# A 16-batch early-fusion network on one core: Phi scaled in the last attention's end, the down biases and cleared sums moved among the rough logits, more unread products in the fronts, the tree weights awaited at first use

**Profile.** How to read it: one execution, slowest core, us unless ns; L and a number is a source line. 1 busy time by engine, 2 the same in 40 slices (tenths; PEclk the granted TensorE clock), 3 DMA queues, 4 the chain that set the end, 5 groups by cost and what they waited for, 6 DMA issues and landing times. The chain is left out here.

```text
span 2561.2 us, 52598 instructions
## 1 busy us (share of the span) xinstructions
PE 2327.5 (91%) x18199; PEld 2047.2 (80%) x18199; DVE 1322.8 (52%) x3939; ACT 870.8 (34%) x2148; POOL 517.4 (20%) x616
## 2 busy tenths in 40 slices
PE   9968999997994899997999879999787999999997
PEld 9957999996873789996888667777557888888986
DVE  3663333335997211113888635655577264472744
ACT  2411222224881233332333213433344343342430
POOL 1223322322432444431222110000021010010100
PEclk9979999998995899999999867999889999999999
DMA  3124455611102686662000000000002633527265
GB/s 117 29 64 134 143 163 156 181 53 45 51 25 63 198 239 207 205 177 59 20 19 1 10 4 6 7 7 9 12 15 63 178 95 103 167 56 201 73 160 157
DMA packets 234545, 235.02 MB, mean 92 GB/s; under 512 B 29736, under 2 KB 214942, under 8 KB 234270
## 3 DMA queue, kind: packets, MB, share of 16 engines
q1 hardware_dynamic: 220638, 203.56, 28.5%
q0 software_dynamic: 11520, 27.54, 3.4%
q10 hardware_dynamic: 2240, 1.99, 0.3%
HBM read 277.77 MB, written 35.45 MB: 122 GB/s over the span
## 5 line engine op out<-in xcount | busy, mean ns | idle before, releaser
L572 PE MATMUL f_pg<-f_vxT,f_w 128*128 128x128 f32 x2112 | 260.7, 278 | 3.1 <-DVE f_vxT L642 3.1
L572 PEld LDWEIGHTS f_pg<-f_vxT,f_w 128*128 128x128 f32 x2112 | 256.1, 195 | 4.6 <-DVE f_vxT L642 4.6
L584 PE MATMUL f_po<-f_wd,f_hid 128*128 128x192 f32 x1440 | 254.3, 326 | 1.2 <-DVE f_vout L668 0.7
L584 PEld LDWEIGHTS f_po<-f_wd,f_hid 128*128 128x128 f32 x1440 | 231.2, 190 | 2.0 <-issue 1.7
L545 POOL DMA_INDIRECT f_answers<-f_vout,f_to_row x120 | 118.5, 987 | 422.8 <-DVE f_vout L666 250.6
L653 DVE TENSOR_TENSOR f_hid<-f_silu,f_pg 128x128 f32<-128x128 f32 x336 | 81.8, 284 | 207.1 <-ACT f_silu L621 191.8
L621 ACT ACTIVATE f_silu<-f_pg 128x128 f32<-128x128 f32 x336 | 78.5, 277 | 292.5 <-PE f_pg L578 272.7
L626 ACT ACTIVATE f_hid<-f_pg,f_b 128x128 f32<-128x128 f32 x384 | 106.3, 375 | 196.0 <-PE f_pg L578 196.0
L578 PE MATMUL f_pg<-f_vxT,f_wr 64*128 64x128 f32 x2112 | 151.1, 285 | 0.0
L2565 POOL TENSOR_TENSOR s_small<-s_small,s_half 128x2 f32<-128x2 f32 x64 | 44.4, 693 | 504.6 <-DVE s_small L2892 504.6
L578 PEld LDWEIGHTS f_pg<-f_vxT,f_wr 64*128 64x128 f32 x2112 | 128.0, 188 | 14.7 <-issue 0.4
(11 more groups left out here) (412 smaller groups left out, 4854.0 us busy)
## 6 DMA issues: line engine op xcount, KB each, us to landing
f_wd<-in_L_ffn_W SPq DMA_DIRECT2D x64, 576.0 KB
f_wd<-in_L_ffn_WdT SPq DMA_DIRECT2D x56, 576.0 KB
f_w<-in_L_ffn_W SPq DMA_DIRECT2D x64, 384.0 KB
f_w<-in_L_ffn_WgT SPq DMA_DIRECT2D x56, 384.0 KB
f_w<-in_L_ffn_WuT SPq DMA_DIRECT2D x56, 384.0 KB
s_w<-in_w SPq DMA_DIRECT2D x64, 288.0 KB, 3.7
f_wr<-in_L_ffn_W SPq DMA_DIRECT2D x128, 96.0 KB
s_w<-in_w SPq DMA_DIRECT2D x64, 192.0 KB, 4.2
```

The source lines that it names most:

```text
L572: pe.matmul(pg[j][:, a * ROWS:(a + 1) * ROWS], lift[a][r][:, j * 128:j * 128 + 128], xT[r][:, 0, :], start=(a == 0), stop=False, skip_grou ...
L584: last = pe.matmul(po[:, 0:D], hid[r][:, j, :], wd[r][:, j, :], start=(at == 0), stop=(at == FC - 1))
```

**Starting point.**

- median of 3 runs: 2569.57 us (2563.82 to 2569.94)
- the profiled execution: 2563.13 us, span 2561.2 us
- PE busy: 2327.5 us (91%)
- PE weight loads busy: 2047.2 us (80%)
- DVE busy: 1322.8 us (52%)
- ACT busy: 870.8 us (34%)
- POOL busy: 517.4 us (20%)
- mean granted TensorE clock: 0.942
- `attention2`, walk, `attention3`, slots: start at 1163, 1458, 1469, 1854 us

**Reference program.**

```python
h = h + L2_attn(layernorm(h))        # attention2
logits = einsum('bsd,nd->bsn', layernorm(h), weights_in)      # tree_logits
coeff  = gelu(logit of each node on the token's path)         # walk_tree
h = h + einsum('bsn,nd->bsd', coeff, weights_out)             # added in attention3
q, k, v = layernorm(h) @ w_qkv;  attn = softmax(q @ k * SCALE)
h = h + (attn @ v) @ w_proj + b_proj                          # attention3
x = layernorm(h)
phi_n = phi * rsqrt(sum(phi**2, over the 64 experts) + 1e-6)  # once per launch
logits = einsum('bmd,npd->bmnp', x, phi_n)
D = softmax(logits over tokens);  C = softmax(logits over slots)
Xs = einsum('bmd,bmnp->bnpd', x, D)
Ys = gelu(layernorm(Xs) * g + b @ w1 + b1) @ w2 + b2          # b2: the down biases
Y  = einsum('bsd,bms->bmd', Ys, C);  h = h + Y
```

**Patch.**

1. `attention3`: the products and sums of Phi move from the ends of steps 0 and 1 to the ends of steps 14 (square), 15 (sum) and 16 (scaling, n == B); POOL's power moves behind its sixteenth root.
2. `attention3`, front: ACT's Exp and its table go to `walk_tree`, behind the GELU; ACT waits for the memsets only before it keeps k, v and q. PE's fills are 3, 4, 8 and 2 for 2, 3, 2 and 8, and `tree_sums(1)` stands behind the turn of rows[0]; PE's wait for `biased` 2 is gone.
3. `attention3`, step 0: 5, 8, 8 and 8 fills behind the four rounds of scores.
4. `walk_tree`: 50 fills for 36.
5. `attention2`: the wait for the tree weights stands in step 4 instead of ahead of step 0.
6. `slots_ffn`, preparation: 12 fills ahead of `turn_in(0)`, 3 ahead of `turn_in(1)`, 10 behind it; b2 is turned behind the rough logits of batch 2 and copied ahead of batch 5's copy; `cent` is cleared in six parts ahead of the casts of batches 4, 6, ... 14.

```diff
--- before.py
+++ after.py
@@ -1562,7 +1562,7 @@
         q, q_low = k.sb("a3_q", [128, GROUPS, N], ctx=ctx), k.sb("a3_q_low", [128, GROUPS, N], ctx=ctx)
         low = k.sb("a3_low", [H2, 2, HEADS, 32], ctx=ctx)
         seventeenth = k.sb("a3_seventeenth", [128, 1], ctx=ctx)
-        warm, spare = k.sb("a3_warm", [128, 1], ctx=ctx), k.sb("a3_spare", [H2, 1], ctx=ctx)
+        spare = k.sb("a3_spare", [H2, 1], ctx=ctx)
         probT = [k.sb(f"a3_probT{c}", [H2, EACH, 2 * N], ctx=ctx) for c in range(ROUNDS)]
         raw, rawT, spread, oT = (k.sb(f"a3_{x}", [128, GROUPS * N], ctx=ctx) for x in ("raw", "rawT", "spread", "oT"))
         rden = k.sb("a3_rden", [128, GROUPS * N // 32], ctx=ctx)
@@ -1621,9 +1621,8 @@
 
                     pool.wait_ge(S["rows"], m)
                 nc.gpsimd.tensor_tensor(root[:], var[:], half[:], ALU.pow).then_inc(S["root"], 1)
-                if m == 2:
-                    pool.wait_ge(S["phi_sums"], 2)
-                    nc.gpsimd.tensor_tensor(scale[:], norm[:], minus_half[:], ALU.pow).then_inc(S["phi_norm"], 1)
+            pool.wait_ge(S["phi_sums"], 2)
+            nc.gpsimd.tensor_tensor(scale[:], norm[:], minus_half[:], ALU.pow).then_inc(S["phi_norm"], 1)
 
         @block.tensor
         def _(pe):
@@ -1697,6 +1696,9 @@
 
                             pe.wait_ge(S["low"], n * ROUNDS + c)
                         round_of(s_bank, q, kT[u], c).then_inc(S["scores"], 1)
+                    if isinstance(n, int) and n == 0:
+
+                        fill(pe, k, t_bank[:, 0], 8 if c else 5)
                     if ahead and c == 0:
                         pe.wait_ge(S["rows"], n + 2)
                         pe.wait_ge(S["v"], n + 1)
@@ -1746,17 +1748,16 @@
                     project(s_bank, 0).then_inc(S["q_in"], 1)
 
             turn_gate(0)
-            fill(pe, k, t_bank[:, 0], 2)
+            fill(pe, k, t_bank[:, 0], 3)
             tree_sums(0)
-            fill(pe, k, t_bank[:, 0], 3)
+            fill(pe, k, t_bank[:, 0], 4)
             pe.wait_ge(S["biased"], 1)
             turn_gate(1)
-            fill(pe, k, t_bank[:, 0], 2)
-            tree_sums(1)
             fill(pe, k, t_bank[:, 0], 8)
             pe.wait_ge(S["rows"], 1)
             turn(pe, k, turns[0:H2], rows[0]).then_inc(S["turned"], 1)
-            pe.wait_ge(S["biased"], 2)
+            tree_sums(1)
+            fill(pe, k, t_bank[:, 0], 2)
             pe.wait_ge(S["xT"], 1)
             project(t_bank, 1).then_inc(S["k_in"], 1)
             times_turned(pe, both, xT, wv).then_inc(S["v_in"], 1)
@@ -1806,11 +1807,10 @@
                 if ahead:
                     keep_qkv(n + 1, 1 - u, not isinstance(n, int) or n + 2 < B)
 
-            act.wait_ge(S["preset"], 3)
-            nc.scalar.activation(warm[:], seventeenth[:], ACT.Exp)
             keep_gate(0)
             keep_gate(1)
             keep_x(0)
+            act.wait_ge(S["preset"], 3)
             keep_qkv(0, 0, False)
             all_steps(act, step)
 
@@ -1883,15 +1883,16 @@
                     take_stats(k, h, n - 2)
                 if more:
                     add_tree(n + 2)
-                if isinstance(n, int) and n == 0:
+                if isinstance(n, int) and n == B - 2:
 
                     dve.wait_ge(S["phi_in"], 16)
                     nc.vector.tensor_tensor(sq[:], phi[:], phi[:], ALU.mult).then_inc(S["squared"], 1)
+                if isinstance(n, int) and n == B - 1:
                     dve.wait_ge(S["squared"], 1)
                     nc.vector.tensor_reduce(scale[:], sq[:].rearrange("c a (n p) -> c a p n", p=PER), AXX, ALU.add).then_inc(S["phi_sums"], 1)
                     dve.wait_ge(S["phi_sums"], 1)
                     nc.vector.tensor_scalar(norm[:], scale[:], EPS_PHI, None, ALU.add).then_inc(S["phi_sums"], 1)
-                if isinstance(n, int) and n == 1:
+                if isinstance(n, int) and n == B:
                     dve.wait_ge(S["phi_norm"], 1)
                     for d in range(2):
                         by_slot = phi[:, d, :].rearrange("c (n p) -> c n p", p=PER)
@@ -2080,6 +2081,8 @@
                         last = keys_by_values(2 + part)
                 if second:
                     last.then_inc(S["kv_sums"], 1)
+                if n == 4:
+                    pe.wait_ge(tree.loaded, tree.LOADED)
                 if n >= 4:
                     pe.wait_ge(S["x3T"], n - 3)
                     pe.wait_ge(S["logged3"], n - 4)
@@ -2134,7 +2137,6 @@
             pe.wait_ge(weights.loaded, weights.LOADED)
             pe.wait_ge(S["collected"], 1)
             fill(pe, k, back[:, 0], 12)
-            pe.wait_ge(tree.loaded, tree.LOADED)
             all_steps(step)
 
         @block.scalar
@@ -2295,17 +2297,18 @@
 
         seen, right, act, got = big("seen"), big("right"), big("gelu"), big("got")
         a, b = big("a", 1), big("b", 1)
-        bank = k.ps("tree_bank", [128, 512], ctx)
+        warm, bank = k.sb("tree_warm", [128, 1], ctx=ctx), k.ps("tree_bank", [128, 512], ctx)
         step, gelued = k.sem("tree_step"), k.sem("tree_gelued")
         block = ctx.enter_context(nc.Block())
 
         @block.tensor
         def _(pe):
-            fill(pe, k, bank, 36)
+            fill(pe, k, bank, 50)
 
         @block.scalar
         def _(eng):
             nc.scalar.activation(act[:], logits[:], ACT.Gelu).then_inc(gelued, 1)
+            nc.scalar.activation(warm[:], k.ident[:, 0:1], ACT.Exp)
 
         @block.vector
         def _(dve):
@@ -2581,9 +2584,10 @@
             nc.gpsimd.memset(half[:], -0.5).then_inc(S["consts"], 1)
             for u in range(FETCHED):
                 nc.gpsimd.memset(ys[u][:, :, D:XA], 1.0).then_inc(S["consts"], 1)
-            nc.gpsimd.memset(cent[:], 0.0).then_inc(S["cleared"], 1)
             pool.wait_ge(S["consts"], 1 + FETCHED)
             for b in range(B):
+                if b >= 4 and b % 2 == 0:
+                    nc.gpsimd.memset(cent[:, 3 * (b - 4):min(3 * (b - 4) + 6, TILES), :], 0.0).then_inc(S["cleared"], 1)
                 pool.wait_ge(S["x_kept"], b + 1)
                 if b >= 2:
                     pool.wait_ge(S["rough_logits"], 2 * (b - 1))
@@ -2610,17 +2614,24 @@
                                                  rough_phi[:, d, s * 512:s * 512 + 512], start=(d == 0), stop=(d == 1))
                         last.then_inc(S["rough_logits"], 1)
 
-                pe.wait_ge(S["b2_in"], 16)
-                for d in range(2):
-                    last = pe.transpose(bank[0:EXPERTS3, 7, d * H2:d * H2 + H2], b2_in[:, d, :], k.ident[0:H2, 0:H2])
-                last.then_inc(S["b2_turned"], 1)
+                def turn_b2():
+                    pe.wait_ge(S["b2_in"], 16)
+                    for d in range(2):
+                        last = pe.transpose(bank[0:EXPERTS3, 7, d * H2:d * H2 + H2], b2_in[:, d, :], k.ident[0:H2, 0:H2])
+                    last.then_inc(S["b2_turned"], 1)
+
+                fill(pe, k, bank[:, 7], 12)
                 turn_in(0)
+                fill(pe, k, bank[:, 7], 3)
                 turn_in(1)
+                fill(pe, k, bank[:, 7], 10)
                 pe.wait_ge(S["rough_phi"], 1)
                 for b in range(B):
                     rough(b)
                     if b + 2 < B:
                         turn_in(b + 2)
+                    if b == 2:
+                        turn_b2()
                 pe.wait_ge(S["low"], TILES)
                 pe.transpose(bank[0:TILES, 6, 0:H2], low[:], k.ident[0:H2, 0:H2]).then_inc(S["low_turned"], 1)
 
@@ -2773,9 +2784,10 @@
                 act.wait_ge(S["consts"], 2 + FETCHED)
                 unit(0)
                 unit(1)
-                act.wait_ge(S["b2_turned"], 1)
-                nc.scalar.activation(b2_rows[:], bank[0:EXPERTS3, 7, 0:D], ACT.Copy).then_inc(S["b2_kept"], 1)
                 for b in range(B):
+                    if b == 5:
+                        act.wait_ge(S["b2_turned"], 1)
+                        nc.scalar.activation(b2_rows[:], bank[0:EXPERTS3, 7, 0:D], ACT.Copy).then_inc(S["b2_kept"], 1)
                     act.wait_ge(S["turned_in"], b + 1)
                     nc.scalar.activation(xnT[:, :, b * N:(b + 1) * N], split(b % 2, D, H2), ACT.Copy).then_inc(S["x_kept"], 1)
                     if b + 2 < B:
@@ -2997,7 +3009,7 @@
 
             prepare()
             dve.wait_ge(S["small"], 144)
-            dve.wait_ge(S["cleared"], 1)
+            dve.wait_ge(S["cleared"], 6)
             loops_of(dve, first, experts, both, last)
```

**Outcome.** New time over old: 0.9893, so faster.

| | kernel before | changed kernel |
|---|---|---|
| median, in the same comparison | 2567.34 us (2563.82 to 2569.94, 4 executions) | 2544.33 us (2532.50 to 2551.33, 4 executions) |
| ratio | | 0.9893 [0.9863, 0.9923] |
| the profiled execution, its span | 2563.13, 2561.2 us | 2539.78, 2538.0 us |
| mean granted clock | 0.942 | 0.956 |

What follows compares the result with a forecast made beforehand. TensorE, its matmuls and what they wait for, was taken to bound the kernel, its clock sagging where the change works. Terms -7.0 + 3.0 - 4.1 - 3.4 - 25.9 + 2.35 - 0.2 = -35.3 us gave 2530 us; range 2516 to 2549.

Steps and rivals of the forecast that it cites:

- the rival of a clock that falls in a step: Clock falls again in attention3's step 1 or 2: 2538 to 2551 us, by one of them 2541; chance 0.20.
- the prediction's own sign: In attention3, the prediction is wrong above all if steps 1 and 2 show a clock under 0.9.
- Attention2, -7.0: Tree weights awaited at step 4: turn starts 4.25 us sooner, projections run warm; -7.0 us, bounds -4.25 to -7.4.
- Walk, +3.0: 50 fills for 36 in the tree's walk: extra warm records all on the barrier, +3.0 us, bounds +1.1 to +3.1.
- the prediction's own 1.3 to 1.8 us for an early rise: Walk: if the clock rises as early as in attention2's fills, the whole is 1.3 to 1.8 us shorter.
- Front, -4.1: Attention3's front: first projection at the barrier + 8.0 instead of + 12.1 if the clock stays up; cold fills, -1.5.
- step 0, -3.4: Attention3's step 0 with fills in PE's waits: 18.5 us against 21.86, -3.4 us; cold +7.7.
- Steps 1 and 2, -25.9: Phi out of attention3's steps 0 and 1: step 1 -17.7 us, step 2 -8.2; bounds -4.4 to -27.
- Tail, +2.35: Phi at attention3's end: square, sum and power cost nothing; two products before step 17's transposes exposed, +2.35 us.
- The product that had "half a microsecond to spare": Attention3's tail: oT done at 1834.5 instead of 1830.6, its first reader at 1835.07, so no cost.
- The rival of the held port: Step 16: GpSimd's power holds DVE's product oT, all behind it 2.5 to 3.5 us late: 2533 us; chance 0.14.
- Preparation, -0.2: Slots' preparation with fills and cast alone at 1 to 2 us: -0.2 us; clock rising after 3 us -1.3, never +5.

Runs made afterwards that it cites:

- The two kernels that each hold one half of it: Kernel before with only Phi's work moved: 2544.81 us; kernel before with only the fills and reordering of walk, attention3's front and step 0: 2550.63 us.
- the other two: Kernel before with only the tree weights' wait moved to step 4: 2563.22 us; kernel before with only the slots' preparation changed: 2562.89 us.
- the later 2536.9: The changed kernel run once more without alteration, in a later comparison with the kernel before: 2536.85 us, ratio 0.9876.
- the fills alone: Kernel before with only the fills and reordering of the walk, attention3's front and step 0, Phi unmoved: 2550.63 us, ratio 0.9940.

**Why the prediction was right, and where its terms were off.**

The direction and the mechanism held: the gain is the clock's, regained by taking the stall out of steps 0 and 1 and by fills that hold it in the fronts. The two kernels that each hold one half of it gained 19 and 13 us by the medians (16 and 15 by the ratios), the other two nothing that can be told from zero. The median, 2544.3, and the later 2536.9 lie in the range, both above the forecast of 2530; the first lies above the forecast's own range (2522 to 2539) too, where the rival of a clock that falls in a step stood (2538 to 2551). By the prediction's own sign ("wrong above all if steps 1 and 2 show a clock under 0.9") step 1, at 0.85, failed and step 2, at 1.00, did not. A third of the forecast gain is missing, and one of the four executions passed the range's end of 2549: that the median stayed within owes something to the range's width. Point by point:

- *Attention2, -7.0.* Right for step 0 (the turn came 6.15 to 6.75 us sooner), but "PE has then no gap, so I let the clock stay at 2.4 GHz" was checked only to the end of step 0. The fall that was taken away with the wait could come back behind the next idle, 1.54 us, which stands in the trace of before as well. It did in four of seven profiles. The term was 0 or -6, and 0 lies outside the bounds of -4.25 to -7.4. The 0.57 us for four warm products is a misreading of the earlier trace rows: that row is PEld's, the loads of the weights, and four of the products take 0.84 us there. The 2.6 to 3.0 us for sixteen came out all the same (2.84), since neighbouring products overlap in the records.
- *Walk, +3.0.* +2.35; the clock rose 4.4 us after the start instead of 6.1. (By the prediction's own 1.3 to 1.8 us for an early rise the lower bound was +1.3, not +1.1.) All of it is dead time behind DVE, and, by the one profile with 36 fills and step 1 filled, not needed for steps 1 and 2.
- *Front, -4.1, and step 0, -3.4.* -4.33 and -3.23.
- *Steps 1 and 2, -25.9.* -22.5, and -25.8 when step 1 stayed warm. The rival of a fall in step 1 had its place and cause right (the idle before the lows' turn), but its price was taken from a step that was cold throughout, 13.3 us; the fall of 7 us here cost 3.3. In the changed kernel with 36 fills in the walk one of 34 us cost 15.1 over steps 1 and 2, so the price is anything from 3 to 15. Its chance, 0.20, was too low: step 1 fell in four of six profiles.
- *Tail, +2.35.* Four profiles without Phi in the tail lasted 27.4 to 28.9 us to the cast, mean 28.1; six with it 29.4 to 31.5, mean 29.9. The price is 1.8; the +4.10 of the first pair holds a longer fall (the projection at 4.16 us for 3.02 in the second profile). The product that had "half a microsecond to spare" had none: ScalarE waited 0.39 us for it. The rival of the held port is refuted by oT's 0.76 us.
- *Preparation, -0.2.* -1.1; the cast was put at 1 to 2 us and took 1.22.
- *What had no term.* The slots' main loops, +6.3 us in this pair, most of it in the stages of 100.6 and 96.9 us (96.2 and 94.1 before). It is mostly of the single execution (up to 7.9 us lie between two kernels with the same code there), and up to 2.6 us on the mean may belong to the preparation; the runs don't tell. The forecast took the clock of one execution as the kernel's own, where the time differs by 20 us from one execution to the next.

**What to carry to other kernels.**

Look not only for the long wait that made the clock fall, but for the next short idle behind it: at idles of 1.2 to 1.5 us PE lost the clock in 19 of 24 cases in which no long stall stood just ahead of them, and five or six unread products in each kept it up. Where the output of a vector step has no hurry, put it where its engine idles between two rounds, not at the end of a step that others follow: in the traces the sum and products of Phi cost about 2 us at one place and nothing two rows away. And read several executions before a term of 3 us is believed.

**What the runs showed of the hardware.**

- TensorE's clock fell to 1.2 GHz during or within 2.4 us behind idles of 1.24 to 1.54 us: in step 16 (1.24) in eleven of eleven profiles, in step 1 (1.47) in four of six, in attention2 (1.54) in four of seven without the wait and none of five with it. What decides between the outcomes is not shown. The place isn't tied to the time since the start: attention2 began at 1162.77 us in one kernel and held, at 1162.78 in another and fell.
- A fallen clock stayed down for 7 us (step 1, changed kernel), 14 (attention2), 34 (step 1, 36 fills in the walk), 31 and 51 us (step 1 with the stall), although PE was busy for over nine tenths of that time. Ahead of the stall of 4.5 us a warm stretch of some 43 us (the fills alone, from the middle of the walk on) didn't keep the clock up.
- A product of two SBUF operands on DVE ran in 0.76 us inside a 5.43 us power on GpSimd, undisturbed, in ten profiles; a cast beside a memset took 6.18 us against 1.22 alone.
